# Rows for the experts that lie twice and carry their gate, outputs scaled on their way back by halves, and last norms by pairs of batches, in a transformer block on one core

## The chip, the core and the metric

The kernel runs on one core of a Trainium2 chip, in float32. The metric is the device time of one execution in microseconds; the kernel before took 1778.24 us, the median of three runs (1773.01 to 1778.27). The engines of the core are TensorE (PE, with its weight load as PEld), VectorE (DVE), ScalarE (ACT), GpSimd (POOL) and SyncE (SP, which here only issues transfers). Each works through its own list of instructions in order; they meet by semaphores.

## What is computed

Four sequences of 1024 tokens of 128 numbers go through two blocks. The first is causal attention with 16 heads and a shared latent of 32. The second is attention with 16 heads of 8, then a mixture of experts: each token goes to the two of eight experts with the highest gate, and each expert is a two-layer network of width 512.

```python
x = x + _layernorm(attn(_layernorm(x)))
x = x + _layernorm(ffn(_layernorm(x)))

# inside ffn, after its own attention and the residual:
gates = softmax(flat @ Wgate)
_, top_inds = top_k(gates, 2)
# pos: running number of a token within its expert; keep: pos < capacity (1024)
exp_in = zeros((E, capacity, d)).at[e_flat, p_eff].set(flat[t_flat], mode='drop')
hmid = gelu(einsum('ecd,edf->ecf', exp_in, W1) + b1[:, None, :])
exp_out = einsum('ecf,efd->ecd', hmid, W2) + b2[:, None, :]
moe = zeros((N, d)).at[t_flat].add(exp_out[e_flat, p_g] * gate[:, None])
return x + moe
```

## The kernel before

A host-side planner (class Plan) goes through the work with fixed costs for each engine and writes one list of steps. Every engine's program walks this list and picks its own steps, so the planner's order is the order of the work on each engine. The list covers both attentions: 32 groups of four heads, 16 in the first and 16 in the second (FIRST2 = 16), four groups to a batch. For each group PE computes scores once to find row maxima, which DVE takes from the two halves of tile_ps (line 1475, "max"), and once more into score_ps for the exponentials on ACT (line 923); POOL masks the diagonal (line 703), and PE multiplies by the values (line 1136). Tiles are numbered; tile_at waits until the tile two places before has been consumed (semaphore tile_done).

When a batch's four groups of the second attention are done, its routing steps (post_steps) are mixed in with the next batch's attention: PE transposes the attention output ("turn x", line 1218) and projects it (line 1229), DVE normalizes it into h2_rows ("apply", "gain"), PE transposes again ("turn h") and computes logits, ACT takes the exponential ("exp"), and DVE chooses two experts per token, numbers the tokens ("count") and works out the places (put_at). Before the products for "turn x", the first "project" and "logits", PE waits for tile_done up to the tile just before (function post, to line 1232). DVE writes the number of each token into column 128 of the rows ("ids", line 1659), and POOL sends the rows by indirect DMA to slots_in in DRAM ("scatter", line 672), eight transfers of 128 rows for the first choice (k = 0), and after these have landed and DVE has written new numbers into the same rows, eight for the second (k = 1). The gate stays in SBUF (gate_of). slots_in and token_out are cleared by DMA (semaphore zeroed) from the tensor attended, after the last batch's first attention. The last batch's routing has no attention beside it.

Then come eight experts. Each works on 1024 rows; SP loads weights and rows two experts ahead, after out_done of the expert whose buffers it takes over. PE runs, for each expert, 24 products for the hidden layer (line 1293), 32 for the first half of the output (line 1303), eight transposes of the next expert's rows (line 1283), and 32 for the second half. DVE splits the weights (lines 1707 and 1708) and the turned rows of the next expert into a high and a low part (expert_turned, lines 1711 and 1712), which the next expert's first product waits for, and then adds b2 to the whole output (line 1729). POOL sends the output back by eight indirect transfers to token_out (line 724).

At the end SP fetches both results of every token (line 866), eight loads of 512 KB, two for each batch. For each batch DVE multiplies them by the gate and adds them to the stream (line 1736, 16 instructions of 128x128), takes the statistics (lines 1345, 1352), and computes the inverse deviation by a chain of 14 small steps that wait for each other; ACT applies the norm (line 992, eight instructions), POOL adds the residual (line 733), and SP stores the batch (line 870).

## Time and profile before

| | |
|---|---|
| median of three runs | 1778.24 us |
| the profiled execution | 1778.63 us, span 1776.9 us |
| PE busy | 1536.4 us, 86% |
| DVE busy | 1167.9 us, 66% |
| ACT busy | 794.3 us, 45% |
| POOL busy | 357.2 us, 20% |

The busy shares are of the whole span, and the stages have different limits: attention runs to about 1510 us, the routing of the last batch and its scatters to about 1576, the experts to about 1701, the way back through DRAM to 1720, and the last norms to the end.

### The profile page before, as it was taken

The page shows a single profiled execution, that of the slowest core. Times are in us where ns is not written, and L with a number is a line of the kernel's source. Part 1 is how long each engine was busy: PE and PEld are TensorE (multiplying, and loading weights), DVE is VectorE, ACT ScalarE, POOL GpSimd, SP SyncE. Part 2 cuts the span into 40 slices and gives each one's busy share as a digit, 9 for nine tenths or more (in the row PEclk, how much of TensorE's full clock was granted, in tenths as well). Part 3 has the DMA queues.
Part 4 walks back from the last instruction along what each step waited for, and adds up shares of the span by engine and source line. Part 5 has one row for each costly group of instructions (what it writes and reads, how often), then busy time and mean ns, then how long its engine had stood idle before and what let it go on. Part 6 is the DMA issues. An engine that isn't in the chain of part 4 may idle for free. (4 is left out here: it accounts for less than half of the span.)

```text
span 1776.9 us, 27968 instructions
## 1 busy us (share of the span) xinstructions
PE 1536.4 (86%) x9809; PEld 889.4 (50%) x9809; DVE 1167.9 (66%) x3512; ACT 794.3 (45%) x1601; POOL 357.2 (20%) x469
## 2 busy tenths in 40 slices
PE   4889999999999999999999998999999898349920
PEld 3544555554554545555564555555555554338820
DVE  3675666768667666767568888786887773413326
ACT  1115454454535544455545664545456456013312
POOL 1001111012111211013221131132114114225532
PEclk9569999999999999999998998989899989569965
DMA  3311212012212031011010033010011000114441
GB/s 84 71 37 25 45 28 46 19 37 69 52 37 50 2 107 42 23 37 68 20 42 26 25 150 126 20 35 28 20 28 44 19 2 9 34 31 126 121 108 47
DMA packets 69413, 86.16 MB, mean 48 GB/s; under 512 B 12954, under 2 KB 54953, under 8 KB 68760
## 3 DMA queue, kind: packets, MB, share of 16 engines
q1 hardware_dynamic: 65176, 79.07, 16.9%
q0 software_dynamic: 4096, 5.30, 0.9%
q8 instruction: 78, 1.28, 0.3%
q14 instruction: 63, 0.52, 0.1%
HBM read 31.72 MB, written 29.43 MB: 34 GB/s over the span
## 5 line engine op out<-in xcount | busy, mean ns | idle before, releaser
L1475 DVE CUSTOM_DVE_ANT_0 tile_ps<-tile_ps,late_key 128x128 f32<-128x128 f32 (+7 forms) x1024 | 757.6, 780 | 275.6 <-PE tile_ps L1096 269.4
L923 ACT ACTIVATE probs<-score_ps 128x512 f32<-128x512 f32 (+2 forms) x1280 | 643.9, 557 | 557.1 <-PE score_ps L1118 546.5
L703 POOL TENSOR_SCALAR_AFFINE_SELECT probs<-probs 128x512 f32<-128x512 f32 x256 | 163.0, 638 | 1000.3 <-ACT probs L923 999.5
L1118 PE MATMUL score_ps<-stack,latent 98*128 98x512 f32 (+2 forms) x768 | 252.5, 393 | 12.8 <-ACT probs L923 8.1
L1096 PE MATMUL tile_ps<-stack,q_all 96*128 96x512 f32 (+2 forms) x768 | 238.0, 401 | 19.3 <-DVE max_of L1475 16.4
L1096 PE MATMUL tile_ps<-latent,stack 96*128 96x512 f32 (+2 forms) x768 | 230.9, 394 | 14.8 <-DVE max_of L1475 9.4
L1118 PE MATMUL score_ps<-q_all,stack 104*128 104x512 f32 (+2 forms) x768 | 222.8, 382 | 3.9 <-DMA q_all<-max_rows 3.0
L1096 PEld LDWEIGHTS tile_ps<-stack,q_all 96*128 96x128 f32 x768 | 133.1, 203 | 134.1 <-DVE max_of L1475 93.2
L1118 PEld LDWEIGHTS score_ps<-stack,latent 98*128 98x128 f32 x768 | 130.2, 189 | 117.2 <-issue 49.2
L1096 PEld LDWEIGHTS tile_ps<-latent,stack 96*128 96x128 f32 x768 | 126.4, 198 | 116.4 <-DVE max_of L1475 86.4
L1118 PEld LDWEIGHTS score_ps<-q_all,stack 104*128 104x128 f32 x768 | 133.0, 197 | 80.8 <-ACT probs L923 56.7
L1136 PE MATMUL value_ps<-probs,latent_rows 128*32 128x512 f32 (+3 forms) x1536 | 164.5, 500 | 1.1 <-ACT attended L879 0.3
L1136 PE MATMUL value_ps<-probs,x_rows 128*9 128x512 f32 (+3 forms) x1536 | 163.1, 502 | 0.6 <-POOL probs L703 0.3
L1145 PE MATMUL score_ps<-probs,ones 128*32 128x512 f32 (+3 forms) x1536 | 159.4, 487 | 0.0
L1475 DVE DVE_READ_ACCUMULATOR2_ANT max_of<- 128x1 f32 x1024 | 144.4, 141 | 0.0
L1145 PEld LDWEIGHTS score_ps<-probs,ones 128*32 128x32 f32 x1536 | 49.4, 110 | 76.0 <-issue 70.5
L724 POOL DMA_INDIRECT token_out<-expert_out,out_at x64 | 62.5, 976 | 79.9 <-DVE expert_out L1729 62.0
L672 POOL DMA_INDIRECT slots_in<-late x64 | 63.0, 985 | 65.2 <-issue 65.2
L985 ACT ACTIVATE hidden<-score_ps,b 128x512 f32<-128x512 f32 x64 | 43.5, 688 | 67.7 <-PE score_ps L1293 67.5
L707 POOL COPY wide_inv<-turn_inv 128x512 f32<-128x512 f32 x32 | 22.3, 696 | 201.5 <-DVE turn_inv L1497 201.5
L1293 PE MATMUL score_ps<-expert_in_t,w_parts 128*128 128x512 f32 x192 | 55.6, 429 | 6.0 <-DVE expert_in_t L1712 2.7
L1303 PE MATMUL tile_ps<-w,hidden 128*128 128x128 f32 x512 | 59.6, 275 | 0.0
(164 smaller groups left out, 1212.8 us busy)
## 6 DMA issues: line engine op xcount, KB each, us to landing
stack<-q_high SPq DMA_DIRECT2D x128, 128.0 KB
stack<-q_low SPq DMA_DIRECT2D x64, 128.0 KB
q_all<-q_scratch SPq DMA_DIRECT2D x48, 128.0 KB
stack<-k_scratch SPq DMA_DIRECT2D x192, 32.0 KB
expert_in<-slots_in SPq DMA_DIRECT2D x8, 516.0 KB, 5.8
q_scratch<-products SPq DMA_DIRECT2D x8, 512.0 KB, 3.5
slots_in<-attended SPq DMA_DIRECT2D x2, 2048.0 KB, 8.7
token_out<-attended SPq DMA_DIRECT2D x2, 2048.0 KB, 18.2
```

The costliest lines, as they stand in the source:

```text
L672: pool.indirect_dma_start(out=slots_in, out_offset=bass.IndirectOffsetOnAxis(ap=put_at[:, k, m:m + 1], axis=0), in_=h2_rows[:, m, :], in_o ...
L703: pool.affine_select(out=part, in_=part, compare_op=ALU.is_ge, fill=0.0, base=0, pattern=[[0, GROUP], [1, P]], channel_multiplier=-1).then ...
L724: pool.indirect_dma_start(out=token_out, out_offset=bass.IndirectOffsetOnAxis(ap=out_at[:, e, m:m + 1], axis=0), in_=expert_out[:, e % 2, ...
L923: act.activation(out, scores, ACT.Exp, scale=KDIM ** -0.5 if s.g < FIRST2 else HD2 ** -0.5).then_inc(probs_ready, 1)
L985: act.activation(hidden[:, c, f, :], score_ps[:, unit % 2, :], ACT.Gelu, bias=b1[:, e, f:f + 1]).then_inc(hid_done, 1)
L1096: last = pe.matmul(tile[:, col:col + wide], queries_of(s.g, h, STACK, slice(P * qb, P * (qb + 1))), keys_of(s.g, h, STACK, slice(k0, k0 + ...
L1118: last = pe.matmul(bank[:, at:at + BANK - start], keys_of(s.g, h + k, ROWS2, slice(P * kb, P * (kb + 1))), queries_of(s.g, h + k, ROWS2, s ...
L1136: last = pe.matmul(value_ps[LATENT * h:LATENT * h + (LATENT if s.g < FIRST2 else HD2 + 1), off:], v, probs[:, GROUP * (quad % PROBS) + h, ...
L1145: last = pe.matmul(sum_ps[LATENT * h:LATENT * (h + 1), off:], ones[:, 0:LATENT], probs[:, GROUP * ((QUADS * s.g + s.what) % PROBS) + h, off:],
L1293: mm = pe.matmul(score_ps[:, unit % 2, :], w1_parts[:, e % 2, low_w, P * f:P * (f + 1)], expert_in_t[:, e % 2, low_x, BANK * c:BANK * (c + ...
L1303: last = pe.matmul(tile_ps[:, 1, BANK * c + P * m:BANK * c + P * (m + 1)], hidden[:, c, f, P * m:P * (m + 1)], w2[:, e % 2, f, :], start=f ...
L1475: ins = dve.tensor_tensor_reduce(row, row, late_key[:, SEQ - keys:], 1.0, MASKED, ALU.add, ALU.max, max_of[:, h, qb:qb + 1])
```

## The change

The rows for the experts move into the tensor that attention used for its output (attended) and lie there twice, once for each choice (rows_to), each row 130 numbers wide: 128 of data, the token's number, and the token's gate for that choice. An ACT step "copy" makes the second set from the first. Both sets get their numbers in one DVE step, and the second eight scatters wait for the copy only.

In the expert stage DVE's work is split by halves of the output: output(e, c) adds b2 to half c and multiplies each of its four blocks by the gate column that came with the rows, and signals out_done; the first half is done before the next expert's rows are split, the second after. The splitting of the weights becomes a function of its own, ahead of both. POOL sends each half back when it is ready.

At the end DVE adds the two results without a gate, and the chain for the inverse deviation runs once for two batches, so that ACT gets two batches at a time. PE's three waits for the tile just before become waits for the tile that is read: the last turn of the batch's attention, "turn x", and "turn h". Left out below are new allocations and their names.

```diff
--- before.py
+++ after.py
 CAPACITY = 2 * TOK // EXPERTS
+ROW = DIM + 2
...
     steps += [("post norm", what[:2]) for _, what in norm_pieces(0)] + [("post norm", ("gain", j)) for j in range(2)]
-    more = [("turn h", 0), ("logits", 0), ("exp", 0)]
+    more = [("turn h", 0), ("logits", 0), ("exp", 0), ("copy", 0)]
...
     more += [("number", j) for j in range(2)] + [("place", j) for j in range(8)]
-    for k in range(TOPK):
-        more += [("ids", k)] + [("scatter", (k, m)) for m in range(SB)]
+    more += [("ids", 0)] + [("scatter", (k, m)) for k in range(TOPK) for m in range(SB)]
...
                 self.act = max(self.act, self.chain_at) + cost
-                self.take(self.act + 100)
+                self.take(self.chain_at if kind == "post" and what[0] == "copy" else self.act + 100)
...
-        if name in ("exp", "rescale"):
-            return "ACT", {"exp": 200, "rescale": 1800}[name], b, step
+        if name in ("exp", "copy", "rescale"):
+            return "ACT", {"exp": 200, "copy": 950, "rescale": 1800}[name], b, step
...
+        rows_to = attended[:].rearrange("p g q -> p (g q)")[:, 0:TOPK * SB * ROW].rearrange("p (k n d) -> p k n d", k=TOPK, n=SB)
+        h2_rows = rows_to[:, 0]
...
-        expert_in = sb("expert_in", [P, 2, SB, DIM + 1], F32, last_part)
+        expert_in = sb("expert_in", [P, 2, SB, ROW], F32, last_part)
...
-        slots_in = nc.dram_tensor("slots_in", [EXPERTS * CAPACITY, DIM + 1], F32).ap()
+        slots_in = nc.dram_tensor("slots_in", [EXPERTS * CAPACITY, ROW], F32).ap()
...
-                if m == 0:
+                if m == 0 and k == 0:
                     pool.wait_ge(zeroed, 16 * 5)
-                    pool.wait_ge(ids_ready, TOPK * b + k + 1)
+                    pool.wait_ge(ids_ready, b + 1)
+                    pool.sem_inc(pool_turn, 1)
+                elif m == 0:
+                    pool.wait_ge(copied, b + 1)
...
                     out=slots_in, out_offset=bass.IndirectOffsetOnAxis(ap=put_at[:, k, m:m + 1], axis=0),
-                    in_=h2_rows[:, m, :], in_offset=None, bounds_check=EXPERTS * CAPACITY - 1,
+                    in_=rows_to[:, k, m, :], in_offset=None, bounds_check=EXPERTS * CAPACITY - 1,
...
             for e in range(EXPERTS):
-                pool.wait_ge(out_done, e + 1)
                 for m in range(SB):
+                    if m % CB == 0:
+                        pool.wait_ge(out_done, CHUNKS * e + m // CB + 1)
...
                 rest = slots_in.rearrange("s d -> (s d)")[2 * size:].rearrange("(p f) -> p f", p=P)
-                sp.dma_start(rest, zeros[:, 0:EXPERTS * CAPACITY // P]).then_inc(zeroed, 16)
+                sp.dma_start(rest, zeros[:, 0:EXPERTS * CAPACITY * (ROW - DIM) // P]).then_inc(zeroed, 16)
...
             for e in range(EXPERTS - 2):
-                sp.wait_ge(out_done, e + 1)
+                sp.wait_ge(out_done, CHUNKS * (e + 1))
...
                     rescale(s.g)
+                elif s.kind == "post" and s.what[0] == "copy":
+                    act.wait_ge(h2_ready, s.g + 1)
+                    copy(rows_to[:, 1, :, 0:DIM], rows_to[:, 0, :, 0:DIM]).then_inc(copied, 1)
...
             for b in range(BATCH):
-                act.wait_ge(shift_ready, b + 1)
+                act.wait_ge(shift_ready, b // 2 + 1)
                 for n in range(SB):
-                    row = xn[:, SB * b + n, :]
-                    last = act.activation(row, row, ACT.Identity, bias=shift[:, n:n + 1], scale=rstd[:, n:n + 1])
+                    row, at = xn[:, SB * b + n, :], SB * (b % 2) + n
+                    last = act.activation(row, row, ACT.Identity, bias=shift[:, b // 2, at:at + 1],
+                                          scale=last_rstd[:, b // 2, at:at + 1])
...
                 tile = tile_at(s)
-                if name in ("turn x", "logits") or name == "project" and half == 0:
-                    pe.wait_ge(tile_done, s.tile)
+                if name == "turn x":
+                    pe.wait_ge(tile_done, turns_of[CHUNKS * (FIRST2 + GROUPS * (s.g + 1)) - 1] + 1)
+                if name == "project" and half == 0:
+                    pe.wait_ge(tile_done, tile_of("post", s.g, ("turn x", 0)) + 1)
+                if name == "logits":
+                    pe.wait_ge(tile_done, tile_of("post", s.g, ("turn h", 0)) + 1)
...
                 pe.wait_ge(hid_done, 8 * e + 4 * (c + 1))
-                if c == 0 and e:
-                    pe.wait_ge(out_done, e)
+                if e:
+                    pe.wait_ge(out_done, CHUNKS * (e - 1) + c + 1)
...
                     dve.wait_ge(tile_done, tile_of("post", b, ("project", 1)) + 1)
-                if piece == "apply" and j == 0 and b:
-                    dve.wait_ge(scattered, 16 * TOPK * SB * b)
+                if piece == "apply" and j == 0:
+                    dve.wait_ge(*((scattered, 16 * TOPK * SB * b) if b else (zeroed, 16 * 5)))
...
                     if j == 4:
-                        dve.tensor_tensor(gate_of[:, :, blocks_of(b)], picked[:, :, 0, :], kept, ALU.mult)
+                        dve.tensor_tensor(rows_to[:, :, :, DIM + 1], picked[:, :, 0, :], kept, ALU.mult)
...
                     caught()
-                    if j:
-                        dve.wait_ge(scattered, 16 * SB * (TOPK * b + j))
-                    ins = dve.tensor_scalar(h2_rows[:, :, DIM:DIM + 1], token_no[:].unsqueeze(2), float(TOK * j), None, ALU.add)
+                    for k in range(TOPK):
+                        ins = dve.tensor_scalar(rows_to[:, k, :, DIM:DIM + 1], token_no[:].unsqueeze(2), float(TOK * k), None, ALU.add)
                     ins.then_inc(ids_ready, 1)
-                    if j == TOPK - 1:
-                        mark(dve.tensor_scalar(token_no[:], token_no[:], float(SEQ), None, ALU.add))
-                elif name not in ("exp", "scatter"):
+                    mark(dve.tensor_scalar(token_no[:], token_no[:], float(SEQ), None, ALU.add))
+                elif name not in ("exp", "copy", "scatter"):
...
-            def expert_turned(e):
+            def weights_split(e):
...
                 dve.tensor_tensor(w1_low, w1[:, e % 2, :], w1_high.bitcast(F32), ALU.subtract)
+
+            def output(e, c):
+
+                dve.wait_ge(out_ready, CHUNKS * e + c + 1)
+                if c == 0 and e >= 2:
+                    dve.wait_ge(out_stored[e % 2], 16 * SB * (e // 2))
+                part = expert_out[:, e % 2, CB * c:CB * (c + 1), :]
+                link(dve.tensor_tensor(part, tile_ps[:, 1, BANK * c:BANK * (c + 1)].rearrange("p (n d) -> p n d", d=DIM),
+                                       b2[:, e % 2, :].unsqueeze(1).broadcast_to([P, CB, DIM]), ALU.add))
+                for m in range(CB):
+                    last = dve.tensor_scalar(part[:, m, :], part[:, m, :], expert_in[:, e % 2, CB * c + m, DIM + 1:DIM + 2],
+                                             None, ALU.mult)
+                last.then_inc(out_done, 1)
+
+            def expert_turned(e):
...
+            weights_split(0)
...
                         dve.wait_ge(hid_ready, 8 * e)
+                    weights_split(e + 1)
+                output(e, 0)
+                if e + 1 < EXPERTS:
                     expert_turned(e + 1)
-                dve.wait_ge(out_ready, 2 * (e + 1))
-                if e >= 2:
-                    dve.wait_ge(out_stored[e % 2], 16 * SB * (e // 2))
-                dve.wait_ge(w_in2[e % 2], 48 * (e // 2 + 1))
-                dve.tensor_tensor(expert_out[:, e % 2, :, :], tile_ps[:, 1, :].rearrange("p (n d) -> p n d", d=DIM),
-                                  b2[:, e % 2, :].unsqueeze(1).broadcast_to([P, SB, DIM]), ALU.add).then_inc(out_done, 1)
+                output(e, 1)
+
+            def last_newton_step(j, r):
+                if j % 3 == 0:
+                    return dve.tensor_tensor(last_newton[:], r, r, ALU.mult)
+                if j % 3 == 1:
+                    return dve.scalar_tensor_tensor(out=last_newton[:], in0=last_newton[:], scalar=-0.5, in1=last_var[:],
+                                                    op0=ALU.mult, op1=ALU.mult)
+                return dve.scalar_tensor_tensor(out=r, in0=last_newton[:], scalar=1.5, in1=r, op0=ALU.add, op1=ALU.mult)
...
                 dve.wait_ge(fetched_in[b], 32)
+                part, pair = xn[:, blocks_of(b), :], b // 2
                 for k in range(TOPK):
-                    for n in range(SB * b, SB * (b + 1)):
-                        ins = dve.scalar_tensor_tensor(out=xn[:, n, :], in0=fetched[:, k, n, :], scalar=gate_of[:, k, n:n + 1],
-                                                       in1=xn[:, n, :], op0=ALU.mult, op1=ALU.add)
-                    link(ins)
-                part = blocks_of(b)
-                for _, (piece, j, _) in filter(None, norm_pieces(0)):
-                    if piece == "guess" and j == 1 and b:
-                        dve.wait_ge(normed_last, b)
-                    if piece != "apply":
-                        norm_piece(piece, j, xn[:, part, :], None)
-
-                caught()
-                link(dve.tensor_tensor(newton[:], mean_var[:, :, 0], rstd[:], ALU.mult))
-                dve.tensor_scalar(shift[:], newton[:], -1.0, None, ALU.mult).then_inc(shift_ready, 1)
+                    link(dve.tensor_tensor(part, part, fetched[:, k, blocks_of(b), :], ALU.add))
+                for n in range(SB):
+                    ins = dve.bn_stats(last_stats[:, SB * (b % 2) + n, :], part[:, n, :])
+                link(ins)
+                for n in range(SB * (b % 2), SB * (b % 2 + 1)):
+                    ins = dve.bn_aggr(last_moments[:, n, :], last_stats[:, n, :])
+                link(ins)
+                if b % 2 == 0:
+                    continue
+                r, bits = last_rstd[:, pair, :], last_newton[:].bitcast(I32)
+                link(dve.tensor_scalar(last_var[:], last_moments[:, :, 1], EPS, None, ALU.add))
+                link(dve.tensor_scalar(bits, last_var[:].bitcast(I32), 1, None, ALU.logical_shift_right))
+                link(dve.tensor_scalar(r.bitcast(I32), bits, -1.0, float(HALF_BITS), ALU.mult, ALU.add))
+                for j in range(3 * NEWTON):
+                    link(last_newton_step(j, r))
+                link(dve.tensor_tensor(last_newton[:], last_moments[:, :, 0], r, ALU.mult))
+                dve.tensor_scalar(shift[:, pair, :], last_newton[:], -1.0, None, ALU.mult).then_inc(shift_ready, 1)
```

## Rows read from the trace of the kernel before

**Rows 1.** Stretches: span, length, busy PE, PEld, DVE, ACT, POOL, clock, DMA.
```profile
1060.00:1510.00 450.00, 414.87 (x2485) 235.69 (x2484) 330.06 (x1073) 236.72 (x488) 101.11 (x136) 0.92 0.12 38
...
1576.00:1701.00 125.00, 118.96 (x768) 99.84 (x767) 39.48 (x61) 44.77 (x65) 54.71 (x56) 0.95 0.34 93
...
1720.00:1777.00 57.00, 0.00 (x0) 0.00 (x0) 42.11 (x184) 12.73 (x32) 9.40 (x4) 0.50 0.33 88
```

**Rows 2.** PE's waits, 1060 to 1510: total us, times, longest.
```profile
PE tile_ps L1229 <- DVE max_of L1475: 6.3, 5, 1.6
PE tile_ps L1218 <- DVE max_of L1475: 4.3, 3, 1.5
...
PE value_ps L1136 <- POOL probs L703: 0.3, 1, 0.3
```

**Rows 3.** Timeline of POOL, last batch's scatters: start, length, line [idle before].
```profile
1557.11 0.97 POOL L672 DMA_INDIRECT slots_in<-late  x1 [0.30 <-issue]
1560.36 1.22 POOL L672 DMA_INDIRECT slots_in<-late  x1 [2.29 <-issue]
```

**Rows 4.** Timeline of all engines around one expert's turn: start, length, line.
```profile
1639.60 1.23 DVE L1711 CAST expert_in_t<-tile_ps 128x1024 fp32r<-128x1024 f32 x1 [3.74 <-PE tile_ps L1283]
...
1642.87 1.22 PEld L1293 LDWEIGHTS score_ps<-expert_in_t,w_parts 128*128 128x128 f32 x6
...
1643.23 1.23 DVE L1729 TENSOR_TENSOR expert_out<-tile_ps,b 128x1024 f32<-128x1024 f32 x1 [0.66 <-PE tile_ps L1303]
...
1645.90 0.43 SPq L846 DMA_DIRECT2D expert_in<-slots_in  x1
...
1649.07 0.98 POOL L724 DMA_INDIRECT token_out<-expert_out,out_at  x1 [0.30 <-issue]
...
1649.31 0.43 DVE L1707 CAST w_parts<-w 128x512 fp32r<-128x512 f32 x1 [4.85 <-DMA b<-in_b]
...
1653.22 1.04 PE L1283 MATMUL tile_ps<-ident,expert_in 128*128 128x128 f32 x8
```

**Rows 5.** DVE and ACT groups by shape: busy total us, mean ns, idle before.
```profile
L1565 DVE TENSOR_TENSOR late<-late,affine 128x1024 f32<-128x1024 f32 x8 | 9.8, 1220 | 0.1
...
L1639 DVE TENSOR_TENSOR xn<-tile_ps,xn 128x512 f32<-128x512 f32 x8 | 5.5, 691 | 8.0 <-PE tile_ps L1229 8.0
...
L879 ACT ACTIVATE xn_t<-tile_ps 128x1024 f32<-128x1024 f32 x4 | 4.1, 1024 | 10.1 <-PE tile_ps L1029 10.1
```

**Rows 6.** Timeline of DVE, four subtract-multiplies of one batch's norm: start, length, line.
```profile
1107.48 1.11 DVE L1372 TENSOR_SCALAR late<-xn,mean_var,rstd 128x128 f32<-128x128 f32 x4
```

**Rows 7.** Timeline of the last expert's way out.
```profile
1693.70 7.30 PE L1303 MATMUL tile_ps<-w,hidden 128*128 128x128 f32 x64
...
1703.04 0.97 POOL L724 DMA_INDIRECT token_out<-expert_out,out_at  x1 [2.97 <-DVE expert_out L1729]
...
1711.99 0.97 POOL L724 DMA_INDIRECT token_out<-expert_out,out_at  x1 [0.30 <-issue]
1714.17 11.14 SPq L866 DMA_DIRECT2D fetched<-token_out  x8
```

**Rows 8.** Timeline of the last norms.
```profile
1720.10 4.42 DVE L1736 SCALAR_TENSOR_TENSOR xn<-fetched,gate_of,xn 128x128 f32<-128x128 f32 x16 [17.84 <-DMA fetched<-token_out]
1724.66 1.64 DVE L1345 BATCH_NORM_STATS2 stats<-xn 128x6 f32<-128x128 f32 x8
...
1727.13 0.17 DVE L1356 TENSOR_SCALAR var_eps<-mean_var 128x8 f32<-128x8 f32 x1
...
1729.83 6.50 DVE L1736 SCALAR_TENSOR_TENSOR xn<-fetched,gate_of,xn 128x128 f32<-128x128 f32 x16
...
1733.32 2.34 POOL L733 TENSOR_TENSOR x_rows<-x_back,xn 128x1024 f32<-128x1024 f32 x1 [20.36 <-ACT xn L992]
...
1765.69 3.18 ACT L992 ACTIVATE xn<-xn,shift,rstd 128x128 f32<-128x128 f32 x8 [8.78 <-DVE shift L1748]
```

**Rows 9.** The page's DMA issues: count, KB each, median us to landing.
```profile
expert_in<-slots_in SPq DMA_DIRECT2D x8, 516.0 KB, 5.8
```

9 lines of the change are left out of this document (5 added, 4 removed).

## Prediction

> **What bounds the kernel now.** I first read the busy table by stretches [rows 1]. The kernel is three machines in a row. Up to about 1510 us attention runs with PE busy some nine tenths of the time (414.87 of 450 us in the second attention's stretch), so there a microsecond counts only if PE waits for it. From 1576 to 1701 the experts run, PE busy 118.96 of 125 us. From 1720 to the end PE does nothing, DVE works 42.11 of 57 us, and what DVE does there is the time, plus a tail on ACT, POOL and the last store. Between them lie two stretches that are POOL's scatters and transfers, one after the other. The second view is what PE waits for in the second attention [rows 2]: the transposes and products of the routing steps (lines 1218 and 1229) wait 4.3 and 6.3 us on the DVE maximum of the tile before, whose result they do not read. The third is the timeline around the last batch's scatters [rows 3], the fourth one expert [rows 4]; prices of single operations are in [rows 5, 6], and the last views are the timeline of the end [rows 7, 8] and the list of transfers [rows 9].
>
> The sum is made against the profiled execution: 1778.63 us, of which the span is 1776.9. The median of the runs shown, 1778.24, is 0.4 lower, and I take that 0.4 off at the end. About 0.3% (5.3 us) is what a measurement of this kernel can tell from no change.
>
> **1. Attention: finer waits, one copy more.** PE's three waits become waits on the tile that is really read. At most 4.3 + 6.3 = 10.6 us go [rows 2]. Part comes back: the next maximum tile still needs the tile two places before it, so where only tile work follows, the wait moves to line 1096. I take 60%, as scores and values usually lie in between: -6.4; bounds -10.6 and 0. The wait of the "apply" step on the clearing of the slots is met long before: that is issued four head groups earlier. Each batch gains one ACT copy of 128x1024. The nearest row is a copy of that size out of PSUM, 1.02 us [rows 5]. What is queued behind it on ACT is the next exponential, and PE waits for those. Three of the four lie under attention, so 0 to 3.1 us; ACT is busy about half the stretch [rows 1], so +0.5. The fourth lies under the routing chain of the last batch, which does not need it until the second eight scatters: nothing. The copy also enters the planner, which writes the order of all engines, so the order after it may differ. No row prices that; I allow 6 us either way around zero, about the size of all waits in [rows 2]. Part: **-5.9**.
>
> **2. The last batch's scatters.** Before, the second eight begin only when the first eight have landed and DVE has written the new numbers: the eighth starts at 1557.11, the ninth at 1560.36, 3.25 us later, where consecutive ones start 1.28 apart (1703.04 to 1711.99 is seven steps of the same instruction) [rows 3, 7]. With the rows lying twice they follow on. Saved 3.25 - 1.28 = 1.97, and the ninth's own 1.22 becomes 0.97, +0.25; the second instruction of numbers (some 0.1) and the wait on the copy (0.1 at most, long met) take back 0.2. Sum **-2.0** (-2.3 to -1.5). The gates, which DVE now writes into the rows, were written to a tensor of their own before, in one instruction as well. For batches 0 to 2 the scatters are off the path.
>
> **3. One expert's turn.** Now DVE does, when the first half of the output is ready, the add of 128x512 (0.69 us, line 1639 [rows 5]) and four multiplications by the gate, before it may split the next expert's turned rows. No row shows a one-scalar multiplication of 128x128; four subtract-multiplies of this size take 1.11, that is 0.277 apart [rows 6], and the statistics of a block of the same size 1.64 for eight, 0.205 apart [rows 8]. I take 0.277, the same instruction kind; the other is the low end. In the expert shown, eight transposes (1.04 with their overlap at the start, some 0.9 after the last product, as at 1653.22) stand between the first half's last product and the CAST at 1639.60 [rows 4]; so the half is ready near 1638.7. DVE's new work then ends at 1638.7 + 0.1 + 0.69 + 0.06 + 1.11 = 1640.65, and the CAST that started at 1639.60 starts 1.05 later. It and the equally long low part behind it ended at 1642.09, now at 1643.14; PE's first weight load of the next expert came at 1642.87 and needs it, with some 0.1 of signalling: PE waits about 0.35. That happens between experts, seven times: **+2.4**. With 0.205 it is near 0; with 0.34 each (one instruction's own length) 0.6 seven times, 4.4.
>
> Next in line are the loads that SP issues on the finished output. That signal came at 1643.23 + 1.23 = 1644.46; now the small steps, a half add and four multiplications follow the pair: 1643.14 + 0.6 + 0.75 + 1.11 = 1645.6, 1.15 later. The rows' load is issued at 1645.90 and lands 5.8 later in the median [rows 9], near 1651.7; they are wanted at 1653.22. Of these 1.5 us of room the delay eats 1.15, and PE's own 0.35 gives some back. I count nothing and keep 1 us in all as a bound. Weights land about 1649.31 and their split (DVE) is done three microseconds before the next half is ready, so one more microsecond is covered.
>
> **4. The last expert's way out.** PE's two halves of the last output run from 1693.70 for 7.30, the second ending 1701.0, the first about 1697.4; POOL started scattering at 1703.04, after the whole [rows 7]. Now DVE has the first half done at 1697.4 + 0.1 + 1.86 = 1699.4, POOL starts 0.75 later (as 1703.04 stands to the add's end) at 1700.1, and the second half is ready at 1703.0, before POOL has done four. The eighth starts at 1700.1 + 7 x 1.28 + 0.1 = 1709.2 instead of 1711.99: **-2.8** (-3.1 to -1.5). POOL is free in time, since the expert before also starts earlier.
>
> **5. The last norms.** Let zero be the moment when batch 0 has been fetched, 1720.10 before. Before, a batch takes DVE 16 gate-multiply-adds (4.42, or 6.50 where POOL's add of the batch before lies under them), statistics, and a chain of small steps: 9.7 us the first (1720.10 to 1729.83), 11.95 each of the three later ones (to 1765.69, where the last ACT starts, 45.6 after zero) [rows 8]. 3.18 + 0.15 of ACT, 2.34 of POOL and some 5.5 of storing end the span at 56.8.
>
> After, a batch is two adds of 128x1024 at 1.22 each [rows 5] and their linking (2.55), statistics and aggregates 1724.66 to 1727.13 (2.5): 5.05. Two batches 10.1, one chain of 14 steps at 0.2 (1727.13 to 1729.83, 2.75): batches 0 and 1 go to ACT at 12.9. ACT takes 3.2 each, POOL's adds run from 16.3 to 18.6 and from 19.4 to 21.7. DVE's batches 2 and 3 would be done at 22.9 and the chain at 25.7. But POOL's add stops a DVE instruction that reads two SBUF tensors: the same 16 instructions took 2.08 longer where the 2.34 add ran beside them. Batch 3's two adds fall at 17.9 to 20.4, into both POOL adds: 0.7 for the rest of the first and 2.3 for the second, so the chain ends at 28.6 (25.7 with no stop, 30.4 with both stops in full). Then ACT has two batches, 6.3, POOL 2.4, the store 5.5: 42.9, against 56.8: **-13.9** (-16.8 to -12.1). New here is ACT's extra 3.1 at the end, the price of pairing. Fetching could be late instead: SP issues the eight loads within 11.14 us from 1714.17 [rows 7]; the first pair was in 5.9 after its issue, so by the same step the last is in by about 1731.3, 11.2 after zero, and DVE wants batch 3 at 17.9. Covered.
>
> The Trainium skill (SBUF — State Buffer, Who interferes with whom) says that a DVE instruction with two SBUF inputs and a GpSimd instruction that reads SBUF exclude each other for a whole instruction, as [rows 8] shows with 6.50 against 4.42. By the same section a tensor_scalar may enter a two-port mode that locks GpSimd out of writing scatter descriptors, which would speak against the new gate multiplications: by it the last four, 1.1, would hold up scatters, and the sum would be 1757 instead of the 1756 below.
>
> **The sum.** -5.9 - 2.0 + 2.4 - 2.8 - 13.9 = -22.2; 1778.6 - 22.2 - 0.4 = **1756**.
>
> **Rivals.** (a) Attention gives nothing: PE's wait returns at the next maximum tile, and the new order costs up to 6 us. For it: DVE is busy 330 of 450 us; against: PE is the fuller engine. 1762 to 1768, say 1766.
> (b) The expert loop becomes bound by DVE's string: 0.34 a multiplication and the rows' load late by 0.5 in six experts: +2 + 3, 1761.
> (c) The gate multiplications and POOL's scatters exclude each other. Those of the second half lie beside scatters of the first. If each waits for a whole scatter step, four take 5.1 instead of 1.1, the finished output comes 4.0 later, the rows' load 3.3 too late for six experts (20) and the last way out 2 longer: 1778, no change. Against it: a CAST of 128x512, 0.43 long, began at 1649.31 under a scatter of 0.98 that began at 1649.07, and neither was longer than its like [rows 4]; so the price by the trace is zero.
> That is the lock of the Trainium skill (SBUF — State Buffer, Who interferes with whom) with DVE as the one that waits; the trace shows it for POOL's add and not for descriptors.
> (d) Slower: POOL's queue. In batches 0 to 2 the second eight scatters no longer pause, so 24 scatters of 1.28 may stand ahead of masks that PE's values wait for. If each delays PE by its full length: 30.7, 1787. It decides from 22.2/24 = 0.93 us a scatter for no gain at all. Against it: with 48 scatters in the stretch PE waited 0.3 us for a mask, once [rows 2].
>
> **How the numbers follow.** Forecast 0.62 (own range 1748 to 1764, from the bounds of parts 1, 3 and 5 taken together), (a) 0.20, (b) 0.11, (c) 0.04, (d) 0.03. 1745 to 1769 holds the forecast's case nearly whole and most of (a) and (b). Faster by over 0.3% (under 1773): 0.62 + nearly all of (a) and (b), 0.92; within: (c) and a bad (a), 0.05; slower 0.03.
>
> **What would show it.** Right: in the second attention, lines of the routing products without waits on the maximum; 16 scatters at one pitch in the last batch; the first multiplication about 0.8 us after the half, PE's wait before an expert's first product near 0.35; POOL's first scatter of the last expert before PE's last product; from fetched to end near 43 us, with one stretched add. Wrong: the stretch up to 1510 longer, each expert longer by more than 0.7 us, or DVE waiting for a fetch.

## The result, and the profile after

The kernel after takes 1735.94 us, the median of four runs (1734.53 to 1742.4), beside 1776.08 us before: a ratio of 0.977, with a 95% interval of 0.9747 to 0.9793. The forecast was 1756, with a range of 1745 to 1769; the kernel is 20 us faster than the forecast and 9 faster than the range. The profiled execution of after took 1742.4 us with a span of 1740.7, so the two spans differ by 36.2 us, and the profiled execution is itself the longest of its four.

Where those 36.2 us lie is read from a few marks that both timelines have. First rows of the timeline before that were not shown above: the last turn of the second attention, the last scatter of the last batch, and the first transposes of the experts (start, length, engine, line).

```profile
1508.93 0.26 DVE L1507 RECIPROCAL turn_inv<-tile_ps 128x16 f32<-128x16 f32 x1 [11.08 <-PE tile_ps L1155]
...
1569.56 0.97 POOL L672 DMA_INDIRECT slots_in<-late  x1 [0.30 <-issue]
1575.82 1.94 PE L1283 MATMUL tile_ps<-ident,expert_in 128*128 128x128 f32 x8 [29.80 <-DMA expert_in<-slots_in]
```

The timeline after, with the same marks, and on to the way out that answers to [rows 7]:

```profile
1494.97 0.26 DVE L1522 RECIPROCAL turn_inv<-tile_ps 128x16 f32<-128x16 f32 x1 [15.30 <-PE tile_ps L1166]
...
1542.65 0.97 POOL L678 DMA_INDIRECT slots_in<-attended,late  x1 [0.30 <-issue]
1543.93 0.97 POOL L678 DMA_INDIRECT slots_in<-attended,late  x1 [0.30 <-issue]
...
1552.86 0.97 POOL L678 DMA_INDIRECT slots_in<-attended,late  x1 [0.30 <-issue]
1559.09 1.94 PE L1298 MATMUL tile_ps<-ident,expert_in 128*128 128x128 f32 x8 [27.98 <-DMA expert_in<-slots_in]
...
1675.21 7.31 PE L1318 MATMUL tile_ps<-w,hidden 128*128 128x128 f32 x64
1681.36 0.97 POOL L731 DMA_INDIRECT token_out<-expert_out,out_at  x1 [3.92 <-DVE expert_out L1732]
...
1692.47 11.01 SPq L873 DMA_DIRECT2D fetched<-token_out  x8
1698.30 2.48 DVE L1771 TENSOR_TENSOR xn<-xn,fetched 128x1024 f32<-128x1024 f32 x2 [14.13 <-DMA fetched<-token_out]
```

Each mark less the mark before it, in both kernels, gives the stages:

| stage, to the mark | before | after | difference | forecast |
|---|---|---|---|---|
| last turn of the second attention | 1508.93 | 1494.97 | -14.0 | -5.9 (part 1) |
| last scatter of the last batch | +60.6 | +57.9 | -2.7 | -2.0 (part 2) |
| end of PE's last product | +131.4 | +129.7 | -1.8 | +2.4 (part 3) |
| first batch fetched | +19.1 | +15.8 | -3.3 | -2.8 (part 4) |
| end of the span | +56.8 | +42.4 | -14.4 | -13.9 (part 5) |

Parts 2, 4 and 5 came within 0.7 us. Parts 1 and 3 missed, by 8.1 and 4.2, both in the same direction. The remaining 6 us of the 20 are the distance from the profiled execution to the median.

The next view is what PE waits for in the second attention after (total us, times, longest), between its first and its last turn:

```profile
PE tile_ps L1107 <- DVE max_of L1490: 14.4, 29, 1.1
...
PE value_ps L1147 <- POOL probs L709: 1.4, 2, 1.2
```

The two lines of [rows 2] with 6.3 and 4.3 us, the products of the routing steps (lines 1233 and 1244 now), have no wait left in this stretch. The products of the maxima (line 1107), to which part of the waits was to come back, wait 14.4 us here.

One table of stretches (span, length, busy PE, PEld, DVE, ACT, POOL, clock, DMA share, GB/s) for after: the second attention from first to last turn, and the first expert up to the transposes of the second.

```profile
933.89:1494.97 561.08, 534.62 (x3198) 306.50 (x3198) 436.96 (x1416) 320.18 (x663) 126.58 (x173) 0.93 0.13 42
...
1559.09:1576.02 16.93, 13.24 (x65) 10.13 (x66) 3.98 (x7) 6.67 (x9) 0.00 (x0) 0.78 0.07 18
```

And the same for before:

```profile
933.54:1508.93 575.39, 534.77 (x3198) 303.95 (x3198) 437.23 (x1415) 316.44 (x660) 125.94 (x172) 0.93 0.13 41
...
1575.82:1594.20 18.38, 14.77 (x65) 11.57 (x66) 3.98 (x7) 6.68 (x9) 0.00 (x0) 0.66 0.06 15
```

The reading that carries most below is a subtraction in these rows: length less busy PE is PE's idle time. In the second attention it is 575.39 - 534.77 = 40.6 before and 561.08 - 534.62 = 26.5 after, 14.1 less, while the same 3198 products keep PE busy as long as before. So in this pair of profiles all of part 1 is idle time that went, and none is faster work.

The first expert is 1.45 us shorter (18.38 to 16.93), which is most of the 1.8 in the third line of the table. Its granted clock is 0.78 against 0.66: after 28 us without work PE starts at the lower level, 1.2 GHz (the eight transposes take 1.94 us there and 1.04 later), and here the clock rose earlier, so that the last 18 products of the hidden layer took 5.15 us instead of 6.60. The code of the experts alone does not decide this: four kernels below that have it (the old order, the old waits, the scatter pause put back, sixteen waits) took 18.19 to 18.46 us. But it is not the chance of one execution either: four more kernels that are the same program as after up to this point took 16.91 to 16.93, as did the one with thirty-two waits (16.92), and the three with the experts of before 18.36 to 18.41. What decides it is open.

### The profile page after: what moved, and what is told of

Its sections match the earlier page's. It is cut to its first block, busy times and chain, and to the rows that moved or that the text cites. A ratio compares the mean times of both kernels' runs of the same rounds, so it can differ in the third digit from the quotient of the medians.

```text
span 1740.7 us, 27955 instructions
## 1 busy us (share of the span) xinstructions
PE 1535.4 (88%) x9809; PEld 893.0 (51%) x9809; DVE 1168.3 (67%) x3500; ACT 798.4 (46%) x1605; POOL 356.5 (20%) x469
## 3 DMA queue, kind: packets, MB, share of 16 engines
q8 instruction: 78, 1.28, 0.3%
## 4 chain that ended last, share of the span: by engine, by line
PE 73%; DVE 12%; issue 6%; ACT 6%; DMA 1%; POOL 1%; SPq 1%; POOLq 0%; DVEq 0%; ACTq 0%
PE score_ps L1129 17%; PE tile_ps L1107 17%; PE value_ps L1147 16%; DVE tile_ps L1490 7%; PE score_ps L1156 7%; PE tile_ps L1318 3%; ACT probs L930 2%; PE score_ps L1308 2%; PE tile_ps L1092 2%; PE tile_ps L1184 2%; PE tile_ps L1166 1%; DVE max_of L1490 1%; PE score_ps L1203 1%; ACT hidden L995 1%; PE tile_ps L1046 1%
## 5 line engine op out<-in xcount | busy, mean ns | idle before, releaser
L1107 PE MATMUL tile_ps<-stack,q_all 96*128 96x512 f32 (+2 forms) x768 | 238.6, 401 | 17.2 <-DVE max_of L1490 14.4
L678 POOL DMA_INDIRECT slots_in<-attended,late x64 | 63.0, 985 | 49.4 <-issue 49.4
L713 POOL COPY wide_inv<-turn_inv 128x512 f32<-128x512 f32 x32 | 22.2, 694 | 201.5 <-DVE turn_inv L1512 201.5
L1318 PEld LDWEIGHTS tile_ps<-w,hidden 128*128 128x128 f32 x512 | 59.0, 192 | 0.7
```

The costliest lines, as they stand in the source:

```text
L678: pool.indirect_dma_start(out=slots_in, out_offset=bass.IndirectOffsetOnAxis(ap=put_at[:, k, m:m + 1], axis=0), in_=rows_to[:, k, m, :], i ...
L1107: last = pe.matmul(tile[:, col:col + wide], queries_of(s.g, h, STACK, slice(P * qb, P * (qb + 1))), keys_of(s.g, h, STACK, slice(k0, k0 + ...
L1318: last = pe.matmul(tile_ps[:, 1, BANK * c + P * m:BANK * c + P * (m + 1)], hidden[:, c, f, P * m:P * (m + 1)], w2[:, e % 2, f, :], start=f ...
```

## Experiments

Two theories for the 14 us of attention. The first: PE's finer waits give it, all of the 10.6 us rather than 60%. The second: the planner's new order gives it. A third came up on the way: what lies twice no longer stops DVE in batches 0 to 2. Four kernels take the first two apart, and a fifth (the pause of the scatters put back) tests the third. All are written against the kernel before or after as named. Ratios here and below are to the kernel before on the same chip (medians of 1776.35, 1775.29 and 1777.69 us in the three comparisons; for after, 1776.08).

**The old order in the kernel after.** The list of steps is planned as before; the copy stands right behind the exponential.

```diff
-    more = [("turn h", 0), ("logits", 0), ("exp", 0), ("copy", 0)]
+    more = [("turn h", 0), ("logits", 0), ("exp", 0)]
...
-    more += [("ids", 0)] + [("scatter", (k, m)) for k in range(TOPK) for m in range(SB)]
+    for k in range(TOPK):
+        more += [("ids", k)] + [("scatter", (k, m)) for m in range(SB)]
...
+PLAN.steps = as_before(PLAN.steps)
```

> The changed kernel with the order of steps of the kernel before: the copy stands right behind the exponential and the second step of numbers is dropped, everything else in the planner's list is as before. Theory W (the finer waits give back all 10.6 us, of which none returns at the next maximum, and the new order a further 3): the last turn of the second attention (1508.9 us before, 1495.0 in the changed kernel) near 1498, the time 3 us above the changed kernel's, near 1739. Theory O (the order gives most of the 14 us, the waits about 5): the last turn near 1504, the time near 1745.

**The old waits in the kernel after.**

```diff
-                if name == "turn x":
-                    pe.wait_ge(tile_done, turns_of[CHUNKS * (FIRST2 + GROUPS * (s.g + 1)) - 1] + 1)
-                if name == "project" and half == 0:
-                    pe.wait_ge(tile_done, tile_of("post", s.g, ("turn x", 0)) + 1)
-                if name == "logits":
-                    pe.wait_ge(tile_done, tile_of("post", s.g, ("turn h", 0)) + 1)
+                if name in ("turn x", "logits") or name == "project" and half == 0:
+                    pe.wait_ge(tile_done, s.tile)
```

> The changed kernel, order and all, but PE waits again for the tile just before at turn x, the first project and logits. Theory W: 10 us slower than the changed kernel, near 1746, last turn near 1505, and the routing products wait some 10 us on the maximum again. Theory O: 4 to 5 us slower, near 1741, last turn near 1499.

**The finer waits alone in the kernel before.** The same diff the other way round, and nothing else.

> The kernel before with PE's three finer waits and nothing else. Theory W: 10 us faster than before, near 1766, last turn near 1498. Theory O: 5 us faster, near 1771, last turn near 1504. The prediction's 60 per cent would be 6.4 us.

**The new order alone in the kernel before.** Planned with the copy and without the second step of numbers; the copy is then dropped and the second numbers put back ahead of the second eight scatters.

```diff
+    for s in steps:
+        if s.kind == "post" and s.what == ("copy", 0):
+            continue
+        if s.kind == "post" and s.what == ("scatter", (1, 0)):
+            out.append(Step("post", s.g, ("ids", 1)))
+        out.append(s)
```

> The kernel before with the order of steps that the planner writes for the changed kernel, without the copy itself and with the second step of numbers put back ahead of the second eight scatters. Theory W: 3 us faster than before, near 1773, last turn near 1506. Theory O: 9 us faster, near 1767, last turn near 1500.

| kernel | median us (runs) | ratio to before, interval | 2nd attention | PE busy | PE idle |
|---|---|---|---|---|---|
| before | 1776.35 (17) | | 575.4 | 534.8 | 40.6 |
| new order only | 1776.15 (12) | 0.9994, 0.998 to 1.0008 | 575.5 | 537.1 | 38.4 |
| finer waits only | 1763.82 (6) | 0.9916, 0.9894 to 0.9938 | 561.6 | 530.7 | 30.9 |
| after, old waits | 1753.93 (4) | 0.9875, 0.9861 to 0.989 | 571.9 | 532.4 | 39.5 |
| after, old order | 1741.72 (5) | 0.979, 0.977 to 0.9809 | 557.7 | 527.1 | 30.5 |
| after | 1735.94 (4) | 0.977, 0.9747 to 0.9793 | 561.1 | 534.6 | 26.5 |

The rows behind two lines of this table, first the kernel before with the finer waits (waits of PE, then the stretch):

```profile
PE tile_ps L1096 <- DVE max_of L1479: 16.8, 32, 1.1
...
935.36:1496.96 561.60, 530.73 (x3198) 303.23 (x3198) 436.61 (x1415) 317.07 (x660) 125.94 (x172) 0.94 0.13 42
```

then after with the old waits:

```profile
PE tile_ps L1240 <- DVE max_of L1486: 6.6, 6, 1.6
PE tile_ps L1229 <- DVE max_of L1486: 4.4, 3, 1.5
...
928.79:1500.65 571.86, 532.38 (x3198) 302.26 (x3198) 436.94 (x1415) 319.66 (x663) 126.84 (x173) 0.94 0.13 41
```

The theory of the waits holds. Put into the kernel before they take 9.7 us of idle time (40.6 to 30.9) and 12.5 us of the median; put out of the kernel after they cost 13.0 of idle time and 18 of the median. The waits come back at the two lines, 6.6 and 4.4, as soon as the old condition does. And the wait at the maxima stays what it was: 16.4 us at line 1096 between the same marks before, 16.8 with the finer waits. The order alone gives nothing that the median shows; in idle time it is worth 2.2 in the kernel before and 4.0 beside the finer waits (30.5 to 26.5). Five profiles of one program (further below) lie between 26.4 and 28.7 us of idle time, so a difference of 2 us in this column can be chance, and of the 4.0 only about half is clear of it. The copy and the rows lying twice are what is left between the third and the fifth line of the table, 30.9 and 30.5: 0.4 us of idle time, nothing.

**The pause of the scatters put back.** After, with DVE writing the second numbers only when the first eight scatters have landed, and POOL waiting for that.

```diff
+                    pool.wait_ge(ids_ready, TOPK * b + 2)
...
-                    for k in range(TOPK):
-                        ins = dve.tensor_scalar(rows_to[:, k, :, DIM:DIM + 1], token_no[:].unsqueeze(2), float(TOK * k), None, ALU.add)
+                    if j:
+                        dve.wait_ge(scattered, 16 * SB * (TOPK * b + j))
+                    ins = dve.tensor_scalar(rows_to[:, j, :, DIM:DIM + 1], token_no[:].unsqueeze(2), float(TOK * j), None, ALU.add)
```

> The kernel after, but with the old pause put back: DVE writes the numbers of the second choice only when the first eight scatters of the batch have landed, in a step of its own between them, and POOL's second eight wait for that (the rows still lie twice, so nothing else changes). Theory of the prediction (batches 0 to 2 are off the path): the second attention takes as long as in the kernel after, and the last batch's ninth scatter starts 3.2 instead of 1.3 us behind the eighth: +2 us in all. Rival, from the runs so far: DVE, which must wait for the landing with row maxima queued behind it, holds PE up for some 3.7 us, in batch 2 most of all: +3.7 in the second attention and +2 behind it, about +6 us in all.

The median is 1739.34 us (1732.27 to 1747.09, 5 runs), a ratio of 0.9812 (0.9793 to 0.9831). Its profile has the shortest of all second attentions, 551.9 us with an idle time of 28.3 (27.3 in the mean of the five profiles below, 28.7 at most), although DVE waited 3.7 us for the landing in it, once. The rival falls, and the prediction's sentence that scatters of batches 0 to 2 are off the path stands. In the last batch the pause is back as it was in [rows 3] (timeline of POOL, the eighth and ninth scatter; then the stretch of the second attention and the first expert):

```profile
1528.38 0.97 POOL L691 DMA_INDIRECT slots_in<-attended,late  x1 [0.30 <-issue]
1531.62 1.22 POOL L691 DMA_INDIRECT slots_in<-attended,late  x1 [2.27 <-issue]
...
929.12:1481.02 551.90, 523.64 (x3198) 300.33 (x3198) 437.54 (x1415) 319.52 (x663) 126.67 (x173) 0.95 0.13 43
...
1547.00:1565.46 18.46, 14.89 (x64) 11.60 (x65) 3.99 (x7) 6.67 (x9) 0.00 (x0) 0.66 0.07 16
```

Where after has 1.28 from the eighth to the ninth scatter (1542.65 to 1543.93), this kernel has 3.24: part 2 is worth 1.96 us. The median, 3.4 above after, is within the spread that the next lines show.

**More of such waits, elsewhere.** The two groups of kernels, with and without the old waits, lie 10 to 13 us of idle time apart, but their medians 12.5 to 18. Does a pause of PE cost more than its length? In after, PE is made to wait for the tile just before at one or at two tiles of maxima in each of the 16 groups of the second attention.

```diff
+                if s.g >= FIRST2 and max_items().index(s.what) in (3,):
+                    pe.wait_ge(tile_done, s.tile)
                 tile = tile_at(s)
```

> The kernel after with waits of the old kind put in elsewhere: in each of the 16 groups of the second attention, before the fourth tile of maxima, PE waits until DVE is through with the tile just before (nothing else is changed). So far the kernels with the old waits (before, and two others) take 571.9 to 575.5 us from the first to the last turn of the second attention, those without 551.9 to 561.6, 16.7 apart in the mean, where the waits listed in the trace add up to only 10.6. Theory 'clock' (a pause of PE costs its length and then again, by half-speed stretches that follow): the stretch grows by 1.6 times the waits that the trace lists at the line of the tiles of maxima; with some 16 waits of 1 us, listed 16, that is about +26 us, and the granted clock over the stretch goes down. Theory 'plain': it grows by what is listed, +16 us, with the clock as before. Theory 'slack' (PE's pauses only move, later waits get shorter): by less than listed.

> The same with two such waits in a group, before the third and the sixth tile of maxima, 32 in all. Theory 'clock': about 1.6 times what is listed, some +50 us for 32 listed; 'plain': +32; 'slack': less. If the loss by the clock grows more slowly than the waits, the ratio of time to listed waits falls from the run with sixteen to this one.

Waits at the line of the maxima and the stretch, with sixteen, then with thirty-two:

```profile
PE tile_ps L1109 <- DVE max_of L1492: 24.1, 38, 1.3
...
937.46:1502.57 565.11, 530.33 (x3198) 304.06 (x3198) 437.47 (x1415) 319.96 (x663) 126.55 (x173) 0.94 0.13 42
```

```profile
PE tile_ps L1109 <- DVE max_of L1492: 33.4, 47, 1.8
...
937.23:1514.46 577.23, 531.66 (x3198) 305.27 (x3198) 438.40 (x1415) 319.68 (x663) 126.63 (x173) 0.93 0.13 41
```

For what they are compared with, five profiles of one and the same program up to the experts: after, and the four kernels that follow below, which change only what comes later. The shortest and the next to longest of those stretches:

```profile
930.51:1482.64 552.13, 523.45 (x3198) 297.57 (x3198) 436.18 (x1416) 319.04 (x663) 126.61 (x173) 0.95 0.13 43
```

```profile
933.16:1494.04 560.88, 534.50 (x3198) 306.27 (x3198) 437.28 (x1415) 320.26 (x663) 126.64 (x173) 0.93 0.13 42
```

With after's 561.1 and two more of 553.7 and 555.9 the mean is 556.7 us, of which 529.4 busy and 27.3 idle. Sixteen waits make that 565.1, with 34.8 idle: 8.4 longer for 7.5 more idle time. Thirty-two make it 577.2 with 45.6 idle: 20.5 longer for 18.3. The waits listed at the line of the maxima grew by about as much, 8.8 and 18.1 over the mean of 15.3 in the five, and not by the 16 and 32 that were expected. So a pause costs 1.1 times its length, as in the plain theory. With thirty-two the theory of 1.6 falls, since it asks for 29 us and the five lie only 9 apart; sixteen alone would not exclude it. The medians, 1750.46 and 1759.75 us, are 14.5 and 23.8 above after, more than the stretch accounts for; in both profiles the first attention, which isn't touched, already ends some 4.5 us later than in the mean of the five (937.46 and 937.23 against 932.8), and why is open.

These rows also show what the comparison of two single profiles can't tell apart: the same instructions keep PE busy for 523.5 us at a granted clock of 0.95 and for 534.5 at 0.93. The profile of after fell at the long end of that.

**Each half scaled twice.** Four more multiplications, by 1.0, in each of the 16 halves, to see how much room DVE's turn has.

```diff
+                    last = dve.tensor_scalar(part[:, m, :], part[:, m, :], 1.0, None, ALU.mult)
+                link(last)
+                for m in range(CB):
```

> The kernel after, but each half of an expert's output is multiplied once more, by 1.0: four more multiplications of 128x128 (0.9 us with their linking) in each of 16 halves. It asks how much room DVE's turn has. In the kernel after the split of the next expert's rows ends at 1624.26 and PE's first weight load of that expert follows at 1624.39. Theory 'edge' (the prediction's model with its pitch corrected to 0.2: the split is just in time): every expert's first product comes 0.9 us later, so the period of an expert grows from 14.68 to about 15.5 us, seven times 0.85, about +6 us, and the last way out 0.9 later: about +7 us. Theory 'room' (PE is not at the edge; the load would have come at that time anyway, and the signal 0.13 before it is chance): the period stays at 14.7 us, and only the last way out, where nothing covers it, comes 0.9 later: +1 us. If the rows' load becomes late as well (signal 1.8 later), both get up to 6 x 1 us more.

First one expert's turn in after (DVE, the add and four multiplications of the first half, the split of the next expert's rows, the same for the second half; then PE's products with them, and the load of the next rows):

```profile
1620.06 1.04 PE L1298 MATMUL tile_ps<-ident,expert_in 128*128 128x128 f32 x8
1620.26 0.69 DVE L1729 TENSOR_TENSOR expert_out<-tile_ps,b 128x512 f32<-128x512 f32 x1 [1.99 <-PE tile_ps L1318]
1620.98 0.88 DVE L1732 TENSOR_SCALAR expert_out<-expert_out,expert_in 128x128 f32<-128x128 f32 x4
1621.77 1.22 DVE L1739 CAST expert_in_t<-tile_ps 128x1024 fp32r<-128x1024 f32 x1
1623.03 1.23 DVE L1740 TENSOR_TENSOR expert_in_t<-tile_ps,expert_in_t 128x1024 fp32r<-128x1024 f32 x1
...
1624.42 6.91 PE L1308 MATMUL score_ps<-expert_in_t,w_parts 128*128 128x512 f32 x24
1625.63 0.88 DVE L1732 TENSOR_SCALAR expert_out<-expert_out,expert_in 128x128 f32<-128x128 f32 x4
```

Then PE's wait for rows in the expert stage with the double scaling (27.4 of the 29.8 is the wait for the first expert's):

```profile
PE tile_ps L1298 <- DMA expert_in<-slots_in: 29.8, 5, 27.4
```

In after an expert's products start 1624.42 - 1620.06 = 4.36 us behind its transposes (4.36 or 4.37 in all seven), and the experts follow each other every 14.68, 14.69 before (once 14.96). With the double scaling these starts lie 4.42 to 4.97 behind, and from the first transposes to the last product's start it is 121.35 instead of 116.12 us: 5.2 longer. 2.4 of it is PE waiting for rows, four times, and some 1.9 the split that comes late. So PE is almost at the edge in after. The multiplications by 1.0 are shorter than those by a gate (0.63 for four) and put only 0.67 us in front of the split, where 0.9 was expected, and PE's start moves by up to 0.60 of it. That leaves 0.07 us of room in after: its weight load comes 0.14 behind the end of the split, and 0.07 behind it where it has to wait. The signal for the next rows, behind two such delays, makes them late by 0.2 to 1.1. The way out is 0.9 longer, 16.7 instead of 15.8. The median, 1737.88 (ratio 0.9784, 0.9766 to 0.9801), shows 2 of these 6 us, within the spread of the attention.

**Outputs sent back whole.** POOL waits for both halves.

```diff
-                    if m % CB == 0:
-                        pool.wait_ge(out_done, CHUNKS * e + m // CB + 1)
+                    if m == 0:
+                        pool.wait_ge(out_done, CHUNKS * e + CHUNKS)
```

> The kernel after, but POOL sends an expert's output back only when both halves are ready. Theory of the prediction (part 4: the halves matter only behind the last expert): the experts keep their period of 14.68 us, and from PE's last product to the moment the first batch is fetched it is 3.3 us longer, 19.1 instead of 15.8: +3 us in all. Rival: sending by halves is what keeps POOL ahead in every expert, so that the later sends hold back the store buffers and with them DVE: the period of an expert grows by some 0.5 us, +7 us in all. Second rival: the last way out is bound by the transfers, not by POOL: no change.

```profile
1668.75 7.30 PE L1318 MATMUL tile_ps<-w,hidden 128*128 128x128 f32 x64
...
1678.46 0.97 POOL L731 DMA_INDIRECT token_out<-expert_out,out_at  x1 [2.99 <-DVE expert_out L1732]
...
1695.51 2.48 DVE L1771 TENSOR_TENSOR xn<-xn,fetched 128x1024 f32<-128x1024 f32 x2 [17.82 <-DMA fetched<-token_out]
```

In this timeline POOL's first scatter starts 2.4 us behind PE's end (1676.05) instead of 1.2 ahead of it, and the fetch is in 19.5 behind it instead of 15.8: 3.7 longer, where 3 were expected. The experts keep their 14.69. The median, 1743.53 (1731.77 to 1745.6, 6 runs; ratio 0.9811, 0.9787 to 0.9834), agrees in sign.

**One chain for each batch.** The last norms without pairing.

```diff
-                if b % 2 == 0:
-                    continue
-                r, bits = last_rstd[:, pair, :], last_newton[:].bitcast(I32)
+                own = slice(SB * (b % 2), SB * (b % 2 + 1))
+                r, bits = last_rstd[:, pair, own], last_newton[:, own].bitcast(I32)
...
-                act.wait_ge(shift_ready, b // 2 + 1)
+                act.wait_ge(shift_ready, b + 1)
```

> The kernel after, but the chain for the inverse deviation runs for each batch by itself, as before (the gates stay in the rows). It asks which half of part 5 gave the 14.4 us at the end: the adds without gates and their better layout, or the pairing. By the prediction's numbers: two chains of 2.75 more on DVE, 5.5, of which one lies where DVE and ACT overlap; ACT gets batch 3 alone, 3.1 less at the end. POOL's adds fall elsewhere, on the adds of batch 2 and 3. From fetched to end: 42.4 + 5.5 - 3.1 = 44.8, 42 to 46 with the stops of DVE's adds. Rival: without the pairing most of the 14 us is lost, since the chain is what ACT waits for: 50 or more.

From fetched (1685.92) to the end (1729.9) it takes 44.0 us instead of 42.4. So the pairing is worth 1.6 of the 14.4 us, and the other 12.8 come from the gate having left for the experts, with two adds of 128x1024 where 16 small instructions were. The median is 1738.85 (ratio 0.9774, 0.9754 to 0.9795).

**The last batch's norm on DVE.** A version that should beat after: when the second chain is done, DVE applies the norm of batch 3 and adds the residual itself, while ACT and POOL do batch 2; the store of batch 3 is issued ahead of that of batch 2.

```diff
...
+            dve.wait_ge(shift_ready, BATCH // 2)
+            dve.wait_ge(x1_loaded, 16 * BATCH)
+            for n in range(SB):
+                at = SB + n
+                ins = dve.tensor_scalar(part[:, n, :], part[:, n, :], last_rstd[:, 1, at:at + 1], shift[:, 1, at:at + 1],
+                                        ALU.mult, ALU.add)
+            link(ins)
+            own = blocks_of(BATCH - 1)
+            dve.tensor_tensor(x[:, own, :], x1_back[:, own, :], part, ALU.add).then_inc(last_ready, 1)
```

> The kernel after, but the last batch's norm is applied and added to the residual by DVE, while ACT and POOL do batch 2, and batch 3 is stored before batch 2's order comes up. Theory (part 5: the end is the chain, then two batches on ACT one behind the other, 6.26 us, then POOL 2.4 and the store): DVE's eight multiply-adds of 128x128 (about 2 us) and its add of 128x1024 (2.5 us) lie beside ACT's first batch, so one ACT batch of 3.1 us goes from the end: from fetched to end 39 to 40 instead of 42.4 us, -3 us in all. Rival: DVE's add with two SBUF operands and POOL's add of batch 2 exclude each other (5.35 instead of 2.48 us in the kernel after), so that the gain is no more than 1 us.

First the end of after, where batches 2 and 3 go one behind the other through ACT (16 instructions, 6.26) and POOL; this answers to [rows 8]. The second line is batch 3's two adds:

```profile
1714.34 2.35 POOL L740 TENSOR_TENSOR x_rows<-x_back,xn 128x1024 f32<-128x1024 f32 x1 [23.09 <-ACT xn L1002]
1715.72 5.35 DVE L1771 TENSOR_TENSOR xn<-xn,fetched 128x1024 f32<-128x1024 f32 x2
1717.39 2.60 POOL L740 TENSOR_TENSOR x_rows<-x_back,xn 128x1024 f32<-128x1024 f32 x1 [0.69 <-ACT xn L1002]
1726.38 6.26 ACT L1002 ACTIVATE xn<-xn,shift,last_rstd 128x128 f32<-128x128 f32 x16 [9.13 <-DVE shift L1787]
```

Then the end with the last batch on DVE:

```profile
1725.49 3.18 ACT L1003 ACTIVATE xn<-xn,shift,last_rstd 128x128 f32<-128x128 f32 x8 [9.13 <-DVE shift L1788]
1725.49 2.14 DVE L1794 TENSOR_SCALAR xn<-xn,last_rstd,shift 128x128 f32<-128x128 f32 x8
1727.66 1.22 DVE L1798 TENSOR_TENSOR x_rows<-x_back,xn 128x1024 f32<-128x1024 f32 x1
1728.82 2.34 POOL L741 TENSOR_TENSOR x_rows<-x_back,xn 128x1024 f32<-128x1024 f32 x1 [9.72 <-ACT xn L1003]
```

DVE is through at 1728.88, just as POOL begins, so the two adds hardly meet, and neither is longer than its like. From fetched (1697.42) to the end (1736.7) it is 39.3 us instead of 42.4: 3.1 less, as expected. The median is 1732.52 us (1729.67 to 1738.43, 5 runs), a ratio of 0.976 (0.9744 to 0.9776), the fastest of all kernels here; the interval overlaps with that of after, and it is the timeline that shows the 3 us.

## Why the prediction was wrong

The 20.1 us between forecast and median are 14.0 in the sum of the parts (36.2 less 22.2) and 6.1 in the step from the profiled execution to the median (6.5, of which the forecast had 0.4).

**Part 1 was mis-sized, 8.1 us.** The mechanism was right: PE waited for a tile that it didn't read, and the signs named for it came true, as the routing products have no wait on the maximum any more. The step that failed is "Part comes back ... I take 60%". Nothing came back: with the finer waits alone the idle time fell by 9.7 of the 10.6 us, and the wait at line 1096 stayed at 16.8 against 16.4. DVE is through with the old tile by the time PE needs its place again. The upper bound was the value to take. The other term, the order, was taken at zero with 6 us either way. It was 4.0 us of idle time beside the finer waits (about 2 of it clear of the spread of equal programs), on the good side and within its bound. The copy's +0.5 was 0. The steps 9.7, 0.4 and 4.0 lead from one kernel to the next, from before to after, and add up to the 14.1.

**Part 3 was mis-sized, 4.2 us, of which 1.5 is the clock.** The step that failed is "I take 0.277". It was the dear end of the two rows, and a misreading of the row: 1.11 divided by four counts the last one's whole length, while in the trace before these four start 0.257 apart. Four multiplications by the gate take 0.88, and the split starts 0.79 behind their start, so the pitch is 0.2, the lower end, for which the text itself says "near 0". By the prediction's model the split would end 4.6 us behind the transposes; it ended 4.2 behind, at 1624.25, 0.14 before PE's weight load. PE waited nothing, and the double scaling shows how little was missing: 0.07 us. The mechanism that the 2.4 stood for is there, and a margin of 0.07 us is less than any reckoning from these rows could tell: that it cost nothing was luck. Another 1.5 are the first expert's clock, which no part of the sum had, and 0.3 the one longer expert before.

**The step to the median, 6.1 us.** The forecast took the profiled execution as good for the median to within 0.4, as it was before. After it lies 6.5 above its median, and the same program's attention alone took 552 to 561 us in five profiles. A range made of the parts' bounds has no room for that; some 5 us either way would have belonged in it for this kernel. With it the low end would have been 1740 instead of 1745, still 4 above the result.

**Parts 2, 4 and 5 were right**, each by its own mechanism. Of the fifteen steps between the scatters of the last batch fourteen are 1.27 or 1.28 and one is 1.51, with a scatter of 1.21 before it, so that the 0.25 counted for the ninth's own length stayed in the time; putting the pause back cost 1.96. POOL's first scatter of the last expert starts 1.2 us before PE's end (0.9 was forecast), and sending whole costs 3.7. The end took 42.4 where 42.9 was worked out, with batch 3's adds lengthened to 5.35 by POOL's two adds (2.48 + 2.87; 3.0 was forecast), and ACT's two batches behind the chain, 6.26.

**The rivals.** (a) falls with the list of PE's waits in the result: they did not return at the next maximum tile. (b) did not happen, but the double scaling brought it about, late split and late rows, at 5.2 us.

(c) has its mechanism and not its price. POOL is not held up: the scatter that starts at 1626.46, beside the multiplications of 1625.63, keeps to the pitch of its neighbours, as do all of the last expert, so the 1 us that the prediction names for the two-port mode isn't to be seen. DVE is held up, most clearly in other experts than that one (DVE's steps behind the split of the rows, and POOL's scatter):

```profile
1580.52 0.32 DVE L1745 CAST out_at<-sent_back 128x8 uint32<-128x8 f32 x1
...
1581.14 0.97 POOL L731 DMA_INDIRECT token_out<-expert_out,out_at  x1 [0.30 <-issue]
1581.60 1.08 DVE L1732 TENSOR_SCALAR expert_out<-expert_out,expert_in 128x128 f32<-128x128 f32 x4
```

In three of the eight second halves the multiplications take 1.02 to 1.08 instead of 0.88. The small CAST takes 0.31 or 0.32 in the six experts where a scatter runs beside it, and ends with that scatter; in the other two, and in all eight with outputs sent whole, where no scatter lies beside it, it takes 0.17. That fits the lock of the Trainium skill (SBUF — State Buffer, Who interferes with whom), with DVE as the one that waits, but not for the whole instruction that the page names: the four multiplications of 1625.63 are through at 1626.51 although a scatter runs from 1625.18 to 1626.15. It costs 0.1 to 0.2 us at a time where the rival had 4.0, and none of it lies in front of the split that PE needs.

(d): PE's wait for a mask is 1.4 us in all, twice, after; before it was 0.3. But it does not come from the pause that is gone: with the pause put back it is 1.4 as well, with the new order alone in the kernel before 1.5, and with the old order and no pause 0.3. So it belongs to the order of steps, and the mechanism of that rival, with its 30.7 us, isn't to be seen.

## What to carry to other kernels

A wait for a tile that isn't read cost nearly its whole length here (9.7 of 10.6 us), where the waiting engine is the full one and its partner has slack at the next real wait: ask whether that partner is done by then before giving part of it back. Where two rows bound an unknown price and an edge lies between them, say on which side of the edge each leaves you, and do not take the middle of the outcome. And compare profiles by busy and idle time of the bounding engine rather than by length alone: here idle time told a 10 us effect apart from a clock that moves the same work by 11 us.
